# Graph layers on an 8192-node adjacency: two of eight half row blocks mapped by ScalarE, one store and one build moved

## The chip, the cores and the metric

The kernel runs on 1 core of one Trainium2 chip. The metric is the device time of one execution in microseconds (us). The kernel before takes 1481.63 us, the median of 3 runs (1478.43 to 1486.0).

## The reference, cut to what matters

The inputs are x (8192 x 64, float32) and adj (8192 x 8192, int32, its entries 0 or 1, 256 MiB), with the small weights of the second layer.

```python
# layer 0
h = maximum(layernorm(x), 0)
x = x + (adj == 1) @ h + h
# layer 1
h = maximum(layernorm(x), 0)
wh = h @ W
e = leaky_relu((wh @ a_src)[:, None] + (wh @ a_dst)[None, :], 0.01)
out = x + softmax(where(adj > 0, e, -1e9), axis=1) @ wh + bias
```

adj is used twice, and all of it is needed for layer 0 before layer 1 can end. The kernel reads it from memory once and keeps it in SBUF as bits for layer 1.

## The kernel before

**Layer 0** is a loop of 16 turns, numbered 0 to 15 here. A turn takes four row blocks of 128 rows, as eight half row blocks (128 x 4096 numbers, 2 MB) that are numbered r = 0 to 7. Each half block passes through five engines:

- SyncE loads it in two quarters of 1 MB into a ring of four quarter buffers `adj_in` (L385). The load of a quarter waits until the quarter four before it has been reduced (semaphore `clamped`, L384), and the loads are issued strictly in order.
- VectorE reduces it, `clamp`: max with 0 and min with 2, from int32 to fp8, into one of two buffers `clamped_adj` (L446). It waits for the landing, and for TensorE's `pack` of the half block two before.
- TensorE packs it, `pack`: 32 matmuls with a constant matrix of powers of four turn 8 rows into one 16-bit number (L626).
- ScalarE moves the packed numbers to SBUF as `0xAAAA - sum`, `evacuate` (L769). Each pair of bits holds 2 minus the value, whatever its block.
- VectorE makes a 0/1 mask of it, `unpack` (L458), and every second half block it stores the bits for layer 1, `keep` (L467, L469). TensorE multiplies the mask with the three bf16 parts of h, `multiply` (L640). After the second half of a row block ScalarE copies the sum, `copy_sum` (L778), and GpSimd adds it to the row block, `add_sum` (L952 to L955).

The order on every engine is written out by hand in its `body(turn, pairs)`, in steps r = 0 to 7. In step r TensorE does `pack(r + 1)`, then `multiply(r)`; VectorE does `clamp(r + 1)`, then `unpack(r)`; ScalarE does `evacuate(r + 1)`, then, after odd r, `copy_sum(r)`. Between these stand the steps of the layer norm and of the projection of the four row blocks of the turn before (`centre` r = 1, `scale` r = 2, `turn_h` r = 3, `project` r = 4 (L657, L659), `take_wh` and `take_exps` r = 5). ScalarE stores the finished rows at r = 0 and loads the next rows of x at r = 6 (L851). GpSimd's `build` (L961 to L973) makes from `wh` and the exponentials the operands `gparts` of layer 1 for these four row blocks; it stands after `add_sum(2)` and ahead of `add_sum(3)`.

**Turns 5 to 12** also do a part of layer 1: for one earlier group of four row blocks a turn (`sup`), in two pairs (j = 0, 1) of row blocks, against the first 16 column blocks. ScalarE makes the signs (L817: pair 0 at r = 0 and 1, pair 1 at r = 2 and 3), VectorE spreads the bits (L317) and splits them (L569, L571: pair 0 at r = 0 and 2, pair 1 at r = 4 and 5), TensorE multiplies (L681: pair 0 at r = 3 and 4, pair 1 at r = 6 and 7), ScalarE copies the sums (r = 4 and 7), GpSimd adds them, `add_pair` (L979, L983: after `add_sum(2)` and after `add_sum(3)`), and ScalarE issues the store of the sums to memory (L831): pair 0 at r = 6, pair 1 at r = 8, that is, as the last of its turn. There is one buffer `pair_sums`, so `add_pair` waits for the landing of the store before it. The places are in

```python
MULTIPLY_AT, COPY_AT, STORE_AT, ADD_AT = ((3, 4), (6, 7)), (4, 7), (6, 8), (2, 3)
```

Below, P0 and P1 are the two pairs, and "the next turn's" steps carry a prime (0', 1', ...).

**Layer 1** then does the rest for 16 groups of four row blocks, with matmuls at L360, signs at L309 and masks at L341 and L344. The diff changes there the row of `partial_sums` that is read back.

Of the kernel before, what the change touches and what calls it, by code (L numbers as in the profile page):

```python
# [18 lines left out]
def gnn_two_layers(  # L19
# [46 lines left out]
    NE = 8  # L66
# [13 lines left out]
    with ctx:  # L80
# [18 lines left out]
        flag = sb("flag", [P, 1], I32)  # L99
        d_abs = sb("d_abs", [P, 2], F32)  # L100
# [3 lines left out]
        partial_dram = nc.dram_tensor("partial_sums", [NE, P, SUP * 2 * DE], F32, kind="Internal").ap()  # L104
# [14 lines left out]
        TWOS = 0xAAAA  # L119
# [99 lines left out]
        clamped, packed, evacuated = sem("clamped"), sem("packed"), sem("evacuated")  # L219
        unpacked, multiplied, kept = sem("unpacked"), sem("multiplied"), sem("kept")  # L220
# [39 lines left out]
        MULTIPLY_AT, COPY_AT, STORE_AT, ADD_AT = ((3, 4), (6, 7)), (4, 7), (6, 8), (2, 3)  # L260
# [107 lines left out]
        with nc.Block() as block:  # L368
            @block.sync
            def _(sp):  # L370
                for k in range(2):
                    sp.dma_start(x_all[:, k], x_rows[:, k * HALF:(k + 1) * HALF, :]).then_inc(x_in[k], 16)

                def body(turn, pairs=()):
                    if pairs:
                        sup, j = pairs[0]
                        sp.wait_ge(s_stored, pairs[-1][0] * 16 + 32)
                        sp.wait_ge(pair_signs, done(sup * 2 + j))
                    for n, (sup, j) in enumerate(pairs):
                        sp.dma_start(pair_s[:, n, :], s_pairs[sup, j].broadcast_to([P, 2 * P])  # L380
                                     ).then_inc(pair_s_in, 16)
                    for m in range(4 * NB):

                        sp.wait_ge(clamped, done(turn * (4 * NB) + m + 1 - 4))  # L384
                        sp.dma_start(adj_in[:, m % 4, :],  # L385
                                     adj_rows[turn * NB + m // 4, :, (m % 4) * QUART:(m % 4 + 1) * QUART]
                                     ).then_inc(adj_landed[m % 4], 16)
                turns(sp, body)

                for s in range(2):  # L390
                    sp.wait_ge(kept, done(T - 1 + s))
                    load_s(sp, s, s)
                sp.wait_ge(x1_stored, 16 * NS)
                sp.wait_ge(wh_stored, 16 * NS + 16)
                sp.wait_ge(s_stored, 16 * NS + 16)

            @block.vector
            def _(dve):
# [121 lines left out]
                def body(turn, pairs=()):  # L520
# [4 lines left out]
                    for r in range(2 * NB):  # L525
                        if r < 2 * NB - 1:
                            if not (first(turn) and r == 0):
                                clamp(turn, r + 1)
                        elif not last_turn(turn):
                            clamp(turn + 1, 0)  # L530
# [85 lines left out]
            def _(pe):  # L616
# [4 lines left out]
                def pack(turn, r):  # L621
                    n = turn * (2 * NB) + r
                    pe.wait_ge(clamped, done(n * 2 + 2))
                    wait_apart(pe, evacuated, done(n + 1 - 2))
                    for t in range(HALF):
                        last = nc.tensor.matmul(psum[:, r % 2, t * W4:(t + 1) * W4],  # L626
                                                clamped_adj[:, r % 2, t, :], pack4[:, :], start=True, stop=True)
                    last.then_inc(packed, 1)
# [43 lines left out]
                def multiply_pair(sup, j, half):  # L672

                    u = sup * 2 + j
                    if half == 0:
                        pe.wait_ge(pair_copied, done(u))
                        wait_apart(pe, pair_masks, u + 1)
# [57 lines left out]
            def _(act):  # L735
                for s in (evacuated, sum_copied, dev_ready, h1_t_ready, s_copied, exp_ready, signs_ready, first_copied,
                          pair_signs, pair_copied):
                    act.sem_inc(s, HEAD)
# [24 lines left out]
                def evacuate(turn, r):  # L763
# [6 lines left out]
                                         psum[:, r % 2, :], ACT.Copy, scale=-1.0, bias=float(TWOS)  # L770
                                         ).then_inc(evacuated, 1)

# [56 lines left out]
                def store_pair(sup, j):  # L829
                    act.wait_ge(pair_added, done(sup * 2 + j + 1))  # L830
                    act.dma_start(partial_dram[sup][:, j * 4 * DE:(j + 1) * 4 * DE],  # L831
                                  pair_sums.rearrange("p n d -> p (n d)")).then_inc(pair_stored, 16)

                def body(turn, pairs=()):
                    sup = turn - 1
                    for r in range(2 * NB):
# [10 lines left out]
                        if r % 2 == 1:  # L847
                            copy_sum(turn, r)
                        if r == 6 and not last_turn(turn):
# [15 lines left out]
                    pair_steps(pairs, 2 * NB)  # L865
# [6 lines left out]
                def pair_steps(pairs, r):  # L872
                    for n, (sup, j) in enumerate(pairs):
# [3 lines left out]
                        if r == STORE_AT[n]:  # L877
                            store_pair(sup, j)

                for stage, k in ((0, 0), (1, 0), (0, 1)):  # L880
                    norm_early(stage, k)
                evacuate(0, 0)
                for stage, k in ((2, 0), (1, 1), (3, 0)):
                    norm_early(stage, k)
                turns(act, body)
# [14 lines left out]
            def _(pool):  # L900
# [4 lines left out]
                pool.sem_inc(pair_added, HEAD)  # L905

                link(nc.gpsimd.memset(pack4[:, :], 0.0))
# [67 lines left out]
                def add_pair(sup, j):  # L975
# [6 lines left out]
                    wait_apart(pool, pair_stored, u * 16 + 16)  # L982
# [8 lines left out]
                def between():  # L991

                    pool.wait_ge(pair_stored, 2 * NE * 16 + 16)
# [4 lines left out]
                def body(turn, pairs=()):  # L998
# [5 lines left out]
                    for r in range(NB):  # L1004
                        add_sum(turn, r)
                        add_pairs(pairs, r)
                        if r == (3 if last_turn(turn) else 2) and not first(turn):
                            build(turn - 1)
# [30 lines left out]
        with nc.Block() as block:  # L1039
            @block.sync  # L1040
            def _(sp):
                general = sp.value_load(flag[0:1, 0:1], min_val=0, max_val=1)
                with sp.If(general == 0):
# [3 lines left out]
                    def load_partial(s, par):  # L1047
                        sp.dma_start(partial_back[:, par], partial_dram[s]).then_inc(partial_in[par], 16)
# [267 lines left out]
```

## Time and profile before

| | us |
|---|---|
| median of 3 runs (lowest, highest) | 1481.63 (1478.43, 1486.0) |
| the profiled execution, its own time | 1481.88 |
| its span, first to last instruction | 1480.1 |
| turns 1 to 4 | 81.2 to 255.0 |
| turns 5 to 12, with the pairs | 255.0 to 699.8 |
| turns 13 to 15 | 699.8 to 830.0 |
| what follows, layer 1 for nearly all of it | 830.0 to 1480.1 |

The mean granted TensorE clock is 0.940. Over the span TensorE is busy 85%, VectorE 77%, ScalarE 58% and GpSimd 25%. A turn is counted here from the start of its first `evacuate` (L769) to that of the next turn. To read the profile one goes from the span in 40 slices to the turns one by one, and then to one turn's timeline: the limits differ between the turns without pairs, those with pairs, and layer 1.

### The profile page before, as it was taken

To read this page: it belongs to the slowest core of one execution; us is meant where nothing else is said; L and a number is where in the kernel's file an instruction comes from. 1 tells how busy PE (TensorE), PEld (TensorE's weight loads), DVE (VectorE), ACT (ScalarE), POOL (GpSimd) and SP (SyncE) were. 2 spreads that over 40 slices of the span, in tenths; PEclk is the share of its full clock that TensorE was granted. 3 is DMA by queue.
4 is the path that set the end of the run, shared out by engine and by line. 5 is a ranking of instruction groups with operands and counts; after the bars stand their busy time and mean duration, and the time that the engine had idled before them with its cause. 6 is when DMAs were issued, how large, how long until landed. Compare 5 with 4: busy or idle time off the path is not lost. (4 is left out here: it accounts for less than half of the span.)

```text
span 1480.1 us, 43307 instructions
## 1 busy us (share of the span) xinstructions
PE 1264.7 (85%) x16613; PEld 1218.5 (82%) x16613; DVE 1146.1 (77%) x2248; ACT 857.1 (58%) x1519; POOL 368.3 (25%) x485
## 2 busy tenths in 40 slices
PE   0677887869779769779778799999999999999997
PEld 0677777868778669769767799999999999999997
DVE  7888888978788678788799666777787766676664
ACT  3222222533543534534212688999989999898992
POOL 3225454254154153253354220000000000000000
PEclk9899999989899889889899899999999999999999
DMA  7799999989789779888999201000010000000000
GB/s 251 296 388 399 417 390 401 354 315 344 283 329 350 259 299 341 304 322 326 351 399 417 84 5 52 23 21 21 21 35 17 9 8 16 16 16 16 2 8 10
DMA packets 77457, 293.06 MB, mean 198 GB/s; under 512 B 31264, under 2 KB 41504, under 8 KB 44592
## 3 DMA queue, kind: packets, MB, share of 16 engines
q1 hardware_dynamic: 55456, 283.17, 50.4%
q10 hardware_dynamic: 21904, 8.51, 2.1%
q8 instruction: 72, 1.18, 0.3%
q14 instruction: 25, 0.20, 0.0%
HBM read 283.20 MB, written 8.45 MB: 197 GB/s over the span
## 5 line engine op out<-in xcount | busy, mean ns | idle before, releaser
L360 PE MATMUL psum<-gparts,arena 128*128 128x195 bf16 x7168 | 620.3, 248 | 9.6 <-issue 9.6
L360 PEld LDWEIGHTS psum<-gparts,arena 128*128 128x128 fp8e4 x7168 | 617.5, 98 | 12.1 <-issue 10.9
L309 ACT ACTIVATE arena<-arena,d_col 128x512 int8<-128x512 f32 x896 | 554.2, 709 | 50.3 <-DVE arena L341 47.9
L640 PE MATMUL psum<-arena 128*128 128x192 bf16 x4096 | 411.3, 266 | 69.9 <-DVE arena L458 63.9
L640 PEld LDWEIGHTS psum<-arena 128*128 128x128 fp8e4 x4096 | 377.3, 106 | 81.6 <-issue 73.5
L446 DVE TENSOR_SCALAR arena<-arena 128x2048 fp8e4<-128x2048 int32 x256 | 327.0, 1308 | 41.8 <-DMA arena<-adj 36.1
L769 ACT ACTIVATE arena<-psum 128x512 uint16<-128x512 f32 x128 | 75.7, 592 | 294.0 <-PE psum L626 212.7
L626 PEld LDWEIGHTS psum<-pack,arena 128*128 128x128 fp8e4 x4096 | 115.9, 96 | 123.0 <-issue 121.4
L626 PE MATMUL psum<-pack,arena 128*128 128x16 bf16 x4096 | 122.1, 169 | 109.9 <-DVE arena L446 109.5
L458 DVE TENSOR_SCALAR arena<-arena 128x512 uint16<-128x512 uint16 x512 | 157.2, 369 | 40.5 <-ACT arena L769 40.5
L341 DVE TENSOR_TENSOR arena<-arena 128x2048 uint16<-128x2048 uint16 x112 | 139.2, 1243 | 51.3 <-ACT arena L309 45.1
L317 DVE TENSOR_SCALAR arena<-words 128x512 uint16 (+1 forms) x448 | 97.9, 293 | 95.9 <-PE psum L360 91.3
L1296 POOL TENSOR_TENSOR arena<-arena,bias_b 128x256 f32<-128x256 f32 x16 | 20.6, 1287 | 517.3 <-DMA arena<-x_rows 490.0
L344 DVE TENSOR_TENSOR arena<-arena 128x2048 uint16<-128x2048 uint16 x112 | 142.1, 1269 | 3.8
L681 PE MATMUL psum<-gparts,words 128*128 128x195 bf16 x1024 | 94.7, 250 | 10.7 <-DVE words L571 10.7
L778 ACT ACTIVATE arena<-psum 128x192 f32<-128x192 f32 x64 | 21.1, 330 | 142.4 <-PE psum L640 142.4
L952 POOL TENSOR_TENSOR arena<-arena 128x64 f32<-128x64 f32 x64 | 30.8, 481 | 277.5 <-ACT arena L778 272.7
L681 PEld LDWEIGHTS psum<-gparts,words 128*128 128x128 fp8e4 x1024 | 89.4, 98 | 12.3 <-issue 11.9
L945 POOL TENSOR_TENSOR arena<-arena 128x256 f32<-128x256 f32 x48 | 53.0, 1105 | 139.7 <-DMA x_rows<-arena 108.1
L817 ACT ACTIVATE words<-gparts,d_col 128x256 int8<-128x256 f32 x128 | 52.7, 493 | 3.6 <-issue 2.6
L817 ACT ACTIVATE gparts<-gparts,d_col 128x256 int8<-128x256 f32 x128 | 52.6, 496 | 0.0
L317 DVE TENSOR_SCALAR words<-words 128x256 uint16 x128 | 29.0, 299 | 22.7 <-PE psum L681 22.7
(107 smaller groups left out, 732.2 us busy)
## 6 DMA issues: line engine op xcount, KB each, us to landing
arena<-adj SPq DMA_DIRECT2D x256, 1024.0 KB, 7.9
arena<-s_row SPq DMA_DIRECT2D x16, 256.0 KB, 3.3
partial_sums<-gparts ACTq DMA_DIRECT2D x16, 130.0 KB, 8.0
arena<-partial_sums SPq DMA_DIRECT2D x8, 260.0 KB, 2.7
arena<-x ACTq DMA_DIRECT2D x16, 128.0 KB, 18.1
x_rows<-arena ACTq DMA_DIRECT2D x16, 128.0 KB, 6.9
wh_rows<-arena ACTq DMA_DIRECT2D x16, 128.0 KB, 13.1
gparts<-s_row SPq DMA_DIRECT2D x16, 128.0 KB, 4.4
```

Source lines behind the costliest of these rows:

```text
L309: last = nc.scalar.activation(sign[:, h % 2, k, :], s_rows[:, par, :], ACT.Sign, bias=d_col[:, t:t + 1])
L317: last = nc.vector.tensor_scalar(e16[m], w16, by, 0x4040, op, ALU.bitwise_and)
L341: nc.vector.tensor_tensor(l16, e16, g16, ALU.bitwise_and).then_inc(low_ready, 1)
L344: nc.vector.tensor_tensor(e16, e16, l16, ALU.bitwise_xor).then_inc(masks_ready, 1)
L360: last = nc.tensor.matmul(psum[:, 4 * par + b, g * 3 * DE:(g + 1) * 3 * DE], m[:, slot, (h % 2) * HC + k, b * P:(b + 1) * P].bitcast(FP8), ...
L446: nc.vector.tensor_scalar(clamped_adj[:, r % 2, q * HALF // 2:(q + 1) * HALF // 2, :].rearrange("p t i -> p (t i)"), adj_in[:, 2 * (r % 2) ...
L458: last = nc.vector.tensor_scalar(m16[:, :, k, :], words4[:, r % 4, :, :], 6 - 2 * k, 0x4040, ALU.logical_shift_left, ALU.bitwise_and)
L626: last = nc.tensor.matmul(psum[:, r % 2, t * W4:(t + 1) * W4], clamped_adj[:, r % 2, t, :], pack4[:, :], start=True, stop=True)
L640: last = nc.tensor.matmul(psum[:, bank, 0:3 * D], m8[:, t, :], h_parts[:, tt, :, :].rearrange("p c d -> p (c d)"), start=(tt == 0), stop=( ...
L681: last = nc.tensor.matmul(psum[:, 2 + b, g * 3 * DE:(g + 1) * 3 * DE], m[:, t, b * P:(b + 1) * P].bitcast(FP8), gparts[:, t, g, :, :].rear ...
L769: nc.scalar.activation(words4[:, r % 4, :, :].rearrange("p t w -> p (t w)"), psum[:, r % 2, :], ACT.Copy, scale=-1.0, bias=float(TWOS)).th ...
L817: last = nc.scalar.activation(pair_sign[j][:, t, :], pair_s[:, n, :], ACT.Sign, bias=d_col[:, t:t + 1])
```

## The change

Three things are changed.

1. Two of the eight half row blocks, r = 5 and 7, are no longer reduced by VectorE. ScalarE reduces them with `Sign(adj - 1)`, to -1, 0 or 1 (`compare`), in two instructions of 128 x 2048 with the bias from a column `minus_one`. Their `evacuate` subtracts from 0x5555 in place of 0xAAAA, so that the bits come out the same. `compare(r + 2)` stands in step r of ScalarE's order, behind `evacuate(r + 1)` and `copy_sum(r)`, for r = 3 and 5. What waited for `clamped` waits for `clamped` or `compared`.
2. The second pair's store moves from the end of its turn (r = 8) to r = 1 of the next turn, behind that turn's second half of P0's signs. The first pair's store moves from r = 6 to r = 7. Turn 5 stores a row of zeros that nothing reads, and the store of the last pair stands behind turn 12.
3. GpSimd's `build` moves behind `add_sum(3)` and `add_pair` of P1, to the end of the turn.

```diff
-        partial_dram = nc.dram_tensor("partial_sums", [NE, P, SUP * 2 * DE], F32, kind="Internal").ap()
+        partial_dram = nc.dram_tensor("partial_sums", [NE + 1, P, SUP * 2 * DE], F32, kind="Internal").ap()
-        TWOS = 0xAAAA
+        TWOS, ONES = 0xAAAA, 0x5555
-        MULTIPLY_AT, COPY_AT, STORE_AT, ADD_AT = ((3, 4), (6, 7)), (4, 7), (6, 8), (2, 3)
+        MULTIPLY_AT, COPY_AT, STORE_AT, ADD_AT = ((3, 4), (6, 7)), (4, 7), (7, 1), (2, 3)
+        COMPARED = (5, 7)
+        CLAMPED = tuple(r for r in range(2 * NB) if r not in COMPARED)
+        def reduced(turn, r):
+            kinds, s = (COMPARED, compared) if r in COMPARED else (CLAMPED, clamped)
+            return s, turn * (2 * len(kinds)) + 2 * kinds.index(r)
...
-                        sp.wait_ge(clamped, done(turn * (4 * NB) + m + 1 - 4))
+                        if m < 4:
+                            s, n = reduced(turn - 1, m // 2 + 2 * NB - 2)
+                        else:
+                            s, n = reduced(turn, m // 2 - 2)
+                        sp.wait_ge(s, done(n + m % 2 + 1))
...
-                            if not (first(turn) and r == 0):
+                            if not (first(turn) and r == 0) and r + 1 not in COMPARED:
                                 clamp(turn, r + 1)
...
-                    pe.wait_ge(clamped, done(n * 2 + 2))
+                    s, k = reduced(turn, r)
+                    pe.wait_ge(s, done(k + 2))
...
+                        pe.wait_ge(g_built, done(CT // SUP))
                         wait_apart(pe, pair_masks, u + 1)
...
-                                         psum[:, r % 2, :], ACT.Copy, scale=-1.0, bias=float(TWOS)
+                                         psum[:, r % 2, :], ACT.Copy, scale=-1.0, bias=float(ONES if r in COMPARED else TWOS)
                                          ).then_inc(evacuated, 1)
+                def compare(turn, r):
+                    n = turn * (2 * NB) + r
+                    act.wait_ge(packed, done(n + 1 - 2))
+                    for q in range(2):
+                        wait_apart(act, adj_landed[2 * (r % 2) + q], (turn * NB + (r // 2 + 1)) * 16)
+                        nc.scalar.activation(
+                            clamped_adj[:, r % 2, q * HALF // 2:(q + 1) * HALF // 2, :].rearrange("p t i -> p (t i)"),
+                            adj_in[:, 2 * (r % 2) + q, :], ACT.Sign, bias=minus_one[:, :], saturate=False
+                            ).then_inc(compared, 1)
...
-                    act.dma_start(partial_dram[sup][:, j * 4 * DE:(j + 1) * 4 * DE],
+                    act.dma_start(partial_dram[sup + 1][:, j * 4 * DE:(j + 1) * 4 * DE],
...
                         if r % 2 == 1:
                             copy_sum(turn, r)
+                        if r + 2 in COMPARED:
+                            compare(turn, r + 2)
...
-                    pair_steps(pairs, 2 * NB)
...
                         if r == STORE_AT[n]:
-                            store_pair(sup, j)
+                            store_pair(sup - j, j)
...
-                turns(act, body)
+                def between():
+                    store_pair(NE - 1, 1)
+                turns(act, body, between)
...
-                    wait_apart(pool, pair_stored, u * 16 + 16)
+                    wait_apart(pool, pair_stored, u * 16 + 32)
...
                         add_sum(turn, r)
                         add_pairs(pairs, r)
-                        if r == (3 if last_turn(turn) else 2) and not first(turn):
-                            build(turn - 1)
+                    if not first(turn):
+                        build(turn - 1)
```

The rest of the diff sets up `minus_one` and zeros in `pair_sums` (two GpSimd memsets at the start), the semaphore `compared`, and reads row `s + 1` of `partial_sums` back in layer 1.

## Rows read from the trace of the kernel before

**Rows 1.** The page: DMA share over the span in 40 slices.

```profile
DMA  7799999989789779888999201000010000000000
```

**Rows 2.** Windows: length, busy PE PEld DVE ACT POOL, PEclk, DMA share, GB/s.

```profile
81.20:255.00 173.80, 138.29 (x2104) 127.18 (x2102) 148.07 (x289) 46.06 (x81) 77.14 (x102) 0.91 1.01 398
255.00:305.00 50.00, 45.40 (x657) 43.00 (x658) 45.38 (x95) 23.58 (x52) 18.15 (x26) 0.93 0.97 358
305.00:699.80 394.80, 318.39 (x4582) 300.18 (x4580) 316.45 (x645) 170.00 (x372) 154.92 (x211) 0.90 0.84 314
699.80:830.00 130.20, 104.23 (x1554) 95.90 (x1552) 110.57 (x222) 35.91 (x66) 55.16 (x75) 0.91 0.92 365
830.00:1480.10 650.10, 625.15 (x7210) 621.07 (x7207) 461.45 (x918) 561.47 (x930) 38.65 (x42) 0.98 0.07 17
```

**Rows 3.** Waits in turns 6 to 12: total us, times, longest us.

```profile
ACT arena L769 <- issue: 71.9, 7, 13.0
PE psum L640 <- DVE arena L458: 40.8, 19, 7.5
DVE arena L458 <- ACT arena L769: 35.5, 7, 7.5
```

**Rows 4.** Timeline, all engines, end of turn 7 and start of turn 8.

```profile
413.40 2.22 POOL L961 TENSOR_TENSOR g_full<-arena 128x260 f32<-128x260 f32 x2
...
423.76 0.31 POOL L952 TENSOR_TENSOR arena<-arena 128x64 f32<-128x64 f32 x1
...
428.60 0.34 ACTq L831 DMA_DIRECT2D partial_sums<-gparts  x1
429.45 0.60 ACT L769 ACTIVATE arena<-psum 128x512 uint16<-128x512 f32 x1 [8.16 <-issue]
...
430.08 0.90 DVE L458 TENSOR_SCALAR arena<-arena 128x512 uint16<-128x512 uint16 x4 [3.14 <-ACT arena L769]
```

**Rows 5.** Timeline, all engines, the middle of turn 8.

```profile
441.29 1.22 DVE L569 TENSOR_TENSOR words<-words 128x2048 uint16<-128x2048 uint16 x1 [1.17 <-ACT words L817]
...
443.69 2.35 DVE L446 TENSOR_SCALAR arena<-arena 128x2048 fp8e4<-128x2048 int32 x2
...
446.67 0.94 PE L626 MATMUL psum<-pack,arena 128*128 128x16 bf16 x32
...
447.47 2.80 PE L640 MATMUL psum<-arena 128*128 128x192 bf16 x32
...
450.30 0.33 ACT L778 ACTIVATE arena<-psum 128x192 f32<-128x192 f32 x1 [1.98 <-PE psum L640]
450.54 2.91 PE L681 MATMUL psum<-gparts,words 128*128 128x195 bf16 x32
...
453.61 1.18 DVE L317 TENSOR_SCALAR words<-words 128x256 uint16 x8 [2.64 <-PE psum L681]
...
456.82 1.01 PE L657 MATMUL psum<-arena,w_cat 64*1 64x512 f32 x2
...
457.76 1.10 PE L659 MATMUL psum<-w_cat,arena 64*128 64x66 f32 x8
```

**Rows 6.** Groups by line, turn 0: ScalarE on 2048 numbers a partition.

```profile
L755 ACT ACTIVATE gparts<-gparts 128x2048 f32<-128x2048 f32 x2 | 3.8, 1902 | 8.4 <-DVE gparts L419 8.4
```

**Rows 7.** One line of layer 1, ScalarE with a bias column: ns min/median/max.

```profile
L309 ACT ACTIVATE arena<-arena,d_col x896: 704/707/726, 825.5 to 1449.9; 128x512 int8<-128x512 f32 x180
```

**Rows 8.** The page's DMA issues: count, KB each, median us to landing.

```profile
arena<-adj SPq DMA_DIRECT2D x256, 1024.0 KB, 7.9
...
arena<-partial_sums SPq DMA_DIRECT2D x8, 260.0 KB, 2.7
arena<-x ACTq DMA_DIRECT2D x16, 128.0 KB, 18.1
```

**Rows 9.** TensorE's timeline in turn 4: a wait, and what follows it.

```profile
226.26 0.94 PE L626 MATMUL psum<-pack,arena 128*128 128x16 bf16 x32 [2.78 <-DVE arena L446]
227.06 4.46 PE L640 MATMUL psum<-arena 128*128 128x192 bf16 x32
```

More of the change, by code:

```diff
@@ L99, in gnn_two_layers @@
         flag = sb("flag", [P, 1], I32)
+        minus_one = sb("minus_one", [P, 1], F32)
         d_abs = sb("d_abs", [P, 2], F32)
@@ L219, in gnn_two_layers @@
         clamped, packed, evacuated = sem("clamped"), sem("packed"), sem("evacuated")
+        compared = sem("compared")
         unpacked, multiplied, kept = sem("unpacked"), sem("multiplied"), sem("kept")
@@ L735, in _ @@
             def _(act):
-                for s in (evacuated, sum_copied, dev_ready, h1_t_ready, s_copied, exp_ready, signs_ready, first_copied,
+                for s in (evacuated, compared, sum_copied, dev_ready, h1_t_ready, s_copied, exp_ready, signs_ready, first_copied,
                           pair_signs, pair_copied):
@@ L877, in pair_steps @@
                         if r == STORE_AT[n]:
-                            store_pair(sup, j)
+                            store_pair(sup - j, j)
                 for stage, k in ((0, 0), (1, 0), (0, 1)):
                     norm_early(stage, k)
+                act.wait_ge(consts_ready, 1)
                 evacuate(0, 0)
@@ L904, in _ @@
                 pool.sem_inc(g_built, HEAD)
-                pool.sem_inc(pair_added, HEAD)
+                nc.gpsimd.memset(pair_sums, 0.0).then_inc(pair_added, HEAD)
+                nc.gpsimd.memset(minus_one[:, :], -1.0)
                 link(nc.gpsimd.memset(pack4[:, :], 0.0))
@@ L991, in between @@
                 def between():
-                    pool.wait_ge(pair_stored, 2 * NE * 16 + 16)
+                    pool.wait_ge(pair_stored, 2 * NE * 16 + 32)
                 LINKS = 3 + 2 * NB + 5
@@ L1047, in load_partial @@
                     def load_partial(s, par):
-                        sp.dma_start(partial_back[:, par], partial_dram[s]).then_inc(partial_in[par], 16)
+                        sp.dma_start(partial_back[:, par], partial_dram[s + 1]).then_inc(partial_in[par], 16)
                     def rows(s, par, lo, more=True, partial=False):
```

## The prediction, on record before the changed kernel ran

> **What bounds the kernel now.** I read the page's slices first [rows 1]. The DMA engines are full in the first 22 of 40 slices, with a dip in the middle, and nearly idle afterwards. So layer 0 is one regime, or two, and layer 1 another. Nothing of the change runs in the second: of its 650.1 us TensorE is busy 625, and only a row number changes there. All that follows is about layer 0.
>
> Cut into turns [rows 2], the dip is turns 6 to 12: 394.8 us, 56.4 a turn, at a DMA share of 0.84. Turns 1 to 4 and 13 to 15 take 173.8 + 130.2 = 304.0, 43.4 a turn, at about 400 GB/s: a quarter of 1.05 MB each 2.6 us, so 16 of them need 42. **The turns without pairs wait for memory.** In turns 6 to 12 no engine is full: TensorE has 45.5 us of work a turn (318.4 / 7), VectorE 45.2, ScalarE 24.3.
>
> What stops them, the list of waits says [rows 3]: ScalarE stands for 71.9 us ahead of 7 evacuations, with no engine named, and that passes on: VectorE waits 35.5 us for these 7, and TensorE 40.8 for VectorE's masks, in 19 waits. One turn's timeline shows why [rows 4]. GpSimd builds from 413.40 to 423.76, then adds the last row block and the pair (4.8 us until the store); ScalarE can issue P1's store at 428.60 only, and everything behind it in its order, `evacuate(1)` first, stands for 8.16 us, and VectorE's mask behind it for 3.14. Turn 5 begins without such a store, and takes 50.0.
>
> **The change, part by part.** Times are counted as a ring: from the end of `copy_sum(3)` in one turn of pairs to the same point in the next.
>
> *Store and build.* The store of P1 no longer stands ahead of `evacuate(1')`, nor the build of 10.4 us ahead of the adds. What is late next is what the ring says. The build, its nine operations, now stands behind `add_pair` and ahead of GpSimd's next rows and `add_sum(0')`. It ends 44 us into the ring below (`pack(0')` 25.2, `multiply(7)` and its copy 3.1, adds 4.8, build 10.4), and what stands behind it is first asked for by `copy_sum(5')`, at 64: 20 us of cover, and without it ScalarE would stand there. Its sharing with VectorE moves from `unpack(7)` to `spread` into the next turn's first steps; I count that as even, and 0 to 1.5 us a turn as its bound. P1's store moves past `evacuate(1')`, `evacuate(2')`, the row store's DMA and P0's signs; P0's store past the copies of P1 and of the last sum (rival B). The extra store of zeros, two memsets and TensorE's constant wait for `g_built` lie beside the loads; under 1 us in all.
>
> *Two half blocks to ScalarE.* The trace has no such instruction. 2048 numbers of float32 take 1.90 [rows 6]; with a bias column 512 take 0.707, of which the 896 rows overlap a little [rows 7]. A quarter lies between 1.9 and 4 x 0.707 = 2.8, a half block between 3.7 and 5.7. I take the nearer row, 2.0 for the first quarter and 1.9 for the second: 3.9, against 2.35 on VectorE [rows 5]. That is 7.8 us a turn on an engine with 24 of 56 in use. But `compare(5)` waits behind `copy_sum(3)`, so behind `multiply(3)`, where VectorE's `clamp(5)` ran beside it; and `pack(5)` stands ahead of `multiply(4)` on TensorE. So both compares come to lie on the path, beside nothing of TensorE's own but one pair product each. Queued behind `compare(5)` on ScalarE are a copy, eight signs of 256 numbers (each between half of 0.707 and 0.707 [rows 7]) and `evacuate(5)`: its mask comes 8.8 to 11.7 us into the ring, and `multiply(5)` asks for it at 10.6. I take 0 for that, and 1.1 a turn as its bound. Behind `compare(7)` stand the exponentials and `evacuate(7)`, which `multiply(7)` asks for 7.6 us later; I take that as cover enough.
>
> *The ring in a turn of pairs* [rows 4, 5]: `compare(5)` 3.9. Then TensorE's `pack(5)` 0.94, `multiply(4)` 2.80, `project` 2.04, `pack(6)` 0.94, `multiply(5)` 2.80: 9.5. `copy_sum(5)` 0.33 and `compare(7)` 3.9: 4.2. `pack(7)` 0.94, `multiply(6)` 2.80, P1's second product 2.91, `pack(0')` 0.94: 7.6. `evacuate(0')` 0.60, `unpack(0')` 0.90, spread 1.18, `clamp(2')` 2.35: 5.0. From `unpack(1')` to the end of `copy_sum(3')` I take the stretch as it stands, 430.08 to 450.63: 20.55. Sum 50.8. Where one TensorE group follows another they overlap by 0.15 (`multiply` at 447.47 starts inside `pack`), seven times; hand-overs between engines cost about 0.1, six times: **50.4**. Turns 6 to 12 give 7 x (50.4 - 56.4) = -42.0; turn 5, which had no store ahead of it, +0.4.
>
> *A turn without pairs.* The ring goes through memory. `compare(7)` frees quarter buffers, so the next turn's second half block is loaded only after it. Empty, such a load takes 2.7 - 0.65 + 2.6 = 4.7 (260 KB took 2.7, of which 0.65 at the rate above) [rows 8]; today the median is 7.9, three others being ahead of it, and so the clamp's time doesn't show. From that landing: three quarters on, half block 2 is in, 7.8, and clamped, 9.0. VectorE from `unpack(1)` to `clamp(4)`, 430.08 to 446.04 without the split and its wait (3.6) [rows 4, 5]: 12.4. `pack(4)`, `multiply(3)`, `copy_sum(3)`: 4.1. `compare(5)` 3.9. `pack(5)`, `multiply(4)`, `project`, `pack(6)`, `multiply(5)`, `copy_sum(5)`: 9.9, and 1.66 more, because TensorE then has waited over 4 us: in turns 1 to 5 and 13 to 15, after 8 of its 9 waits of 2.6 us or more ahead of a `pack`, the next `multiply` took 4.0 to 5.3 and not 2.80, most of it at 1.2 GHz and not at 2.4 [rows 9]. First quarter of `compare(7)` 2.0, load 4.7. Sum 47.6; with overlaps and hand-overs **47.3**, against 43.4. Six turns +23.4; turn 15, with no load behind it, +2; turn 0 between 0 and 4, I take 1.
>
> Sum: -42.0 + 0.4 + 23.4 + 2 + 1 = -15.2. The profiled execution's own time is 1481.88 (0.25 above the median), so **1467 us**. The compares' bounds move it by -5 to +45 (two a turn on 8 rings at -0.2 to +1.8 each, one and a half on 6).
>
> **The rivals.**
>
> *A, faster: the compares cost nothing.* If memory keeps ahead of them and TensorE has work beside them, turns without pairs stay at 43.4, and a turn of pairs is TensorE's own run from P0's second product to `pack(0')`, 22.9, with 5.0 and 20.55: 48.5, less overlaps 47.4. 7 x -9.0 and -2.6: 1416 us. For it: ScalarE is idle for more than half of a turn. Against it: `compare` stands behind `copy_sum` in an order that doesn't bend. 0.17.
>
> *B, no change: the wait comes back at r = 1.* P0's store is now issued one step after the load of x, which takes 18.1 us [rows 8], on the same queue. That load is issued some 20 us into the ring, and P1's store stands where P0's signs end and the split starts, at 30.3 + 11.2 = 41.5 [rows 4, 5]: if the store of P0 lands behind the load, and `add_pair` of P1 behind both, the median load just makes it. `evacuate(3')` comes next on ScalarE, and its mask only behind `clamp(4')`, 4.7 us later. A load of 27 us would make ScalarE stand 7 us, 2 beyond that slack, in eight turns: 1483 us. For it: a DMA share that rises with shorter turns. Against it: half as long again is a lot. 0.12.
>
> *C, slower: TensorE runs the ring at its lower clock.* Each compare makes TensorE wait, and [rows 9] show what a wait does to the next group. If all of the ring's `multiply`s slow by 1.66 us (four in a turn of pairs, two more in the others), that is 8 x 6.6 + 6 x 3.3 = 73 us; half of it gives 1504 us. From 0.3 of it on the kernel is slower than before. For it: 8 of 9 waits. Against it: in turns of pairs the wait is only about 1 us, since a pair product lies beside it. 0.21.
>
> The Trainium skill has a rule against the change (ScalarE: Activation LUTs, Rules for kernel authors): max, min and add belong on VectorE, which is the faster one per element. The trace agrees, 2.35 us against 2 x 1.9 for a half block [rows 5, 6]; the same page (What ACT_TABLE_LOAD costs) gives 280 ns and 0.833 ns a number with a bias column, 1.99 us here, by which the sum is the same; no run here shows it with int32 yet.
>
> **How the numbers follow.** A measurement of this kernel tells 0.5% from no change, 7.4 us: faster is below 1474, slower above 1489. The forecast has 0.50, its own range 1450 to 1486, some 0.7 of it below 1474. With A that makes faster 0.53, same 0.26 (B and the rest of the forecast), slower 0.21 (C). The range goes from 1424, into A, to 1500, into C and the upper bound of the compares.
>
> **What would show it.** Right: no wait of ScalarE ahead of `evacuate(1)`; turns of pairs near 50; TensorE waiting before `pack(5)` and `pack(7)` with `compared` as the releaser; turns without pairs at 46 to 48, their DMA share below 1, and a gap in the landings behind `compare(7)`. Wrong: a compare far from 2 us; ScalarE standing ahead of P1's store (B); turns without pairs still at 43 (A); a granted clock in layer 0 below 0.85 (C).

## The result, and the profile after

The changed kernel takes 1532.28 us, the median of 4 runs (1529.91 to 1535.78), against 1483.01 for the kernel before in the same job: 1.035 times as long, interval 1.031 to 1.038. The forecast of 1467 was on the wrong side of no change, and the time lies above its range. The profiled execution took 1535.78 us, with a span of 1534.0.

The windows of the kernel after, in the columns of [rows 2], are cut where its turns begin: turns 1 to 4, turn 5, turns 6 to 12, turns 13 to 15, and what follows. The last three are turns 13, 14 and 15 up to its last `evacuate`.

```profile
89.60:292.00 202.40, 142.92 (x2107) 131.84 (x2106) 126.67 (x272) 75.86 (x96) 61.32 (x93) 0.87 0.88 339
292.00:345.50 53.50, 44.02 (x658) 41.56 (x656) 39.58 (x89) 31.05 (x57) 20.60 (x28) 0.94 0.90 338
345.50:717.90 372.40, 313.93 (x4580) 293.95 (x4578) 282.63 (x616) 221.38 (x399) 147.01 (x210) 0.94 0.87 332
717.90:883.40 165.50, 115.02 (x1568) 105.81 (x1566) 96.17 (x210) 58.23 (x78) 50.57 (x80) 0.80 0.75 286
883.40:1534.00 650.60, 624.25 (x7197) 620.45 (x7194) 461.48 (x918) 561.54 (x930) 38.43 (x42) 0.99 0.06 17
...
717.90:776.70 58.80, 39.08 (x530) 35.94 (x528) 33.02 (x69) 18.43 (x25) 17.80 (x28) 0.77 0.77 289
776.70:831.10 54.40, 39.18 (x529) 35.82 (x527) 32.58 (x68) 17.65 (x23) 16.36 (x26) 0.81 0.81 318
831.10:878.40 47.30, 31.76 (x465) 29.15 (x464) 27.20 (x59) 17.15 (x23) 16.40 (x26) 0.84 0.71 271
```

The gain that was forecast is there in turns 6 to 12, but half of it: 372.4 us where [rows 2] have 394.8. Everywhere else layer 0 is longer. Turns 1 to 4 take 202.4 where they took 173.8, at 339 GB/s in place of 398 and a DMA share of 0.88 in place of 1.01: the DMA engines are no longer full. VectorE waits longer for landings all the same, 29.7 us in these four turns where it waited 17.2, since the next turn's second half block is loaded only behind `compare(7)`: in turn 3 the first half of that compare ends at 233.12, the load is issued at 233.29 and lands at 238.01. Turns 13 to 15 take 160.5 up to the last `evacuate`, where they took 125.2, and turn 0 takes 65.5 in place of 57.0. The granted clock of turns 13 to 15 is 0.80 where it was 0.91, which is below the 0.85 that the prediction named as a sign of rival C; in turns 1 to 4 it is 0.87, in turns 6 to 12 it is 0.94.

The waits of the kernel after in turns 6 to 12, in the columns of [rows 3]:

```profile
POOL gparts L1017 <- DMA partial_sums<-gparts: 43.3, 7, 10.8
DVE arena L460 <- DMA arena<-adj: 39.8, 30, 3.6
...
PE psum L641 <- ACT arena L795: 18.0, 14, 1.5
DVE arena L472 <- ACT arena L785: 14.6, 12, 2.1
ACT words L844 <- POOL arena L989: 13.7, 7, 3.7
...
PE psum L655 <- DVE arena L472: 12.5, 16, 1.2
```

The 71.9 us of ScalarE ahead of seven evacuations are gone. VectorE's wait for `evacuate` falls from 35.5 to 14.6, TensorE's for the masks from 40.8 to 12.5. GpSimd's 43.3 us before `add_pair` of P1, where it waits for the store of P0, hold up none of ScalarE's evacuations here, but the build stands behind them and starts some 6 us a turn later for it. New are 18.0 us of TensorE waiting for `compare` (L795), 1.3 at a time and twice a turn, as foreseen, and 39.8 us of VectorE waiting for landings, which was not. The same wait is 2.7 us in the kernel before, and the forecast's ring of a turn of pairs has no term for it.

The timeline of the kernel after, turn 3, a turn without pairs:

```profile
195.98 1.23 DVE L460 TENSOR_SCALAR arena<-arena 128x2048 fp8e4<-128x2048 int32 x1 [1.42 <-DMA arena<-adj]
...
197.12 1.77 DVE L472 TENSOR_SCALAR arena<-arena 128x512 uint16<-128x512 uint16 x4
...
198.06 1.35 POOL L1005 TENSOR_TENSOR g_full<-g_full,gparts 128x260 f32<-128x260 f32 x2 [0.19 <-POOL gparts L1001]
...
203.34 2.83 DVE L460 TENSOR_SCALAR arena<-arena 128x2048 fp8e4<-128x2048 int32 x2
203.45 1.64 POOL L979 TENSOR_TENSOR arena<-arena 128x256 f32<-128x256 f32 x1 [0.26 <-DMA x_rows<-arena]
...
209.33 2.48 DVE L460 TENSOR_SCALAR arena<-arena 128x2048 fp8e4<-128x2048 int32 x2
...
215.84 0.33 ACT L805 ACTIVATE arena<-psum 128x192 f32<-128x192 f32 x1 [1.98 <-PE psum L655]
216.06 3.88 ACT L795 ACTIVATE arena<-arena,minus_one 128x2048 fp8e4<-128x2048 int32 x2
...
220.09 0.94 PE L641 MATMUL psum<-pack,arena 128*128 128x16 bf16 x32 [3.85 <-ACT arena L795]
...
220.89 4.45 PE L655 MATMUL psum<-arena 128*128 128x192 bf16 x32
...
230.90 0.33 ACT L805 ACTIVATE arena<-psum 128x192 f32<-128x192 f32 x1 [1.67 <-PE psum L655]
...
231.13 1.99 ACT L795 ACTIVATE arena<-arena,minus_one 128x2048 fp8e4<-128x2048 int32 x1
...
235.16 1.00 PE L641 MATMUL psum<-pack,arena 128*128 128x16 bf16 x32 [4.29 <-ACT arena L795]
```

Both compares lie on the path: `copy_sum` (L805) ends, `compare` (L795) begins, and TensorE stands still for 3.85 and 4.29 us until `pack` (L641) can start. The size is as forecast, 3.88 for a half block. So is the order of events in the ring. What differs is VectorE's run, from `unpack(1)` at 197.12 to the end of `clamp(4)` at 211.81: 14.7 us, where the forecast has 12.4. GpSimd's build (L995 to L1007, here its L1005) and its next rows (L979) run beside it, and `unpack` (L472) takes 1.77 in place of 0.90, the clamps (L460) 2.83 and 2.48 in place of 2.35.

The timeline of the kernel after, the step from turn 12 to turn 13:

```profile
720.66 9.69 ACTq L858 DMA_DIRECT2D partial_sums<-gparts  x2
...
729.33 0.65 POOL L1017 TENSOR_TENSOR gparts<-gparts 128x260 f32<-128x260 f32 x1 [4.85 <-DMA partial_sums<-gparts]
...
730.62 0.60 ACT L785 ACTIVATE arena<-psum 128x512 uint16<-128x512 f32 x1 [9.78 <-POOL gparts L1017]
...
732.71 4.78 PE L655 MATMUL psum<-arena 128*128 128x192 bf16 x32 [7.92 <-DVE arena L472]
```

ScalarE issues the store of P0 at 720.66, and the store of the last pair stands right behind it, since no turn with pairs follows. It waits for `add_pair` (L1017), which waits 4.85 us for the store of P0 to land. `evacuate(1)` (L785) waits 9.78 us behind that, and TensorE 7.92. This is the wait that the change takes out of the other turns, left in one place.

### The profile page after: what moved, and what is told of

Its sections match the earlier page's. It is cut to its first block and busy times, and to the rows that moved or that the text cites. A ratio compares the mean times of both kernels' runs of the same rounds, so it can differ in the third digit from the quotient of the medians.

```text
span 1534.0 us, 43316 instructions
## 1 busy us (share of the span) xinstructions
PE 1276.7 (83%) x16613; PEld 1227.9 (80%) x16613; DVE 1068.0 (70%) x2184; ACT 975.7 (64%) x1583; POOL 340.6 (22%) x487
## 5 line engine op out<-in xcount | busy, mean ns | idle before, releaser
L370 PE MATMUL psum<-gparts,arena 128*128 128x195 bf16 x7168 | 620.5, 248 | 13.1 <-issue 10.6
L370 PEld LDWEIGHTS psum<-gparts,arena 128*128 128x128 fp8e4 x7168 | 617.9, 98 | 15.4 <-issue 14.3
L655 PE MATMUL psum<-arena 128*128 128x192 bf16 x4096 | 425.7, 271 | 39.9 <-DVE arena L472 36.2
L655 PEld LDWEIGHTS psum<-arena 128*128 128x128 fp8e4 x4096 | 389.8, 108 | 51.1 <-issue 42.0
L460 DVE TENSOR_SCALAR arena<-arena 128x2048 fp8e4<-128x2048 int32 x192 | 246.3, 1303 | 103.3 <-DMA arena<-adj 96.3
L641 PE MATMUL psum<-pack,arena 128*128 128x16 bf16 x4096 | 122.6, 170 | 186.8 <-DVE arena L460 100.3
L641 PEld LDWEIGHTS psum<-pack,arena 128*128 128x128 fp8e4 x4096 | 115.8, 97 | 202.5 <-issue 201.0
L785 ACT ACTIVATE arena<-psum 128x512 uint16<-128x512 f32 x128 | 75.7, 591 | 239.8 <-PE psum L641 228.4
L472 DVE TENSOR_SCALAR arena<-arena 128x512 uint16<-128x512 uint16 x512 | 146.5, 348 | 86.7 <-ACT arena L785 86.6
L986 POOL TENSOR_TENSOR arena<-arena 128x64 f32<-128x64 f32 x64 | 36.9, 577 | 437.2 <-ACT arena L805 432.4
L795 ACT ACTIVATE arena<-arena,minus_one 128x2048 fp8e4<-128x2048 int32 x64 | 124.2, 1991 | 0.0
L805 ACT ACTIVATE arena<-psum 128x192 f32<-128x192 f32 x64 | 21.2, 331 | 130.0 <-PE psum L655 130.0
L844 ACT ACTIVATE words<-gparts,d_col 128x256 int8<-128x256 f32 x128 | 52.7, 494 | 16.5 <-POOL arena L989 16.5
L979 POOL TENSOR_TENSOR arena<-arena 128x256 f32<-128x256 f32 x48 | 45.3, 943 | 32.0 <-DVE arena L451 13.7
```

The lines of the kernel that those rows point to most:

```text
L370: last = nc.tensor.matmul(psum[:, 4 * par + b, g * 3 * DE:(g + 1) * 3 * DE], m[:, slot, (h % 2) * HC + k, b * P:(b + 1) * P].bitcast(FP8), ...
L460: nc.vector.tensor_scalar(clamped_adj[:, r % 2, q * HALF // 2:(q + 1) * HALF // 2, :].rearrange("p t i -> p (t i)"), adj_in[:, 2 * (r % 2) ...
L472: last = nc.vector.tensor_scalar(m16[:, :, k, :], words4[:, r % 4, :, :], 6 - 2 * k, 0x4040, ALU.logical_shift_left, ALU.bitwise_and)
L655: last = nc.tensor.matmul(psum[:, bank, 0:3 * D], m8[:, t, :], h_parts[:, tt, :, :].rearrange("p c d -> p (c d)"), start=(tt == 0), stop=( ...
L795: nc.scalar.activation(clamped_adj[:, r % 2, q * HALF // 2:(q + 1) * HALF // 2, :].rearrange("p t i -> p (t i)"), adj_in[:, 2 * (r % 2) + ...
L844: last = nc.scalar.activation(pair_sign[j][:, t, :], pair_s[:, n, :], ACT.Sign, bias=d_col[:, t:t + 1])
```

## The experiments

Nine kernels ran behind the changed one, and the seventh once more (e10). The table gives the turns of each profiled execution in us, counted as before (turn 15 up to its last `evacuate`), and the median of the runs with its ratio to the kernel before in the same job. What follows layer 0 is 654.5 to 656.6 us everywhere.

| kernel | 0 | 1–4, each | 5 | 6–12, each | 13 | 14 | 15 | median | ratio (95%) |
|---|---|---|---|---|---|---|---|---|---|
| before | 57.0 | 43.4 | 50.0 | 56.4 | 45.8 | 41.9 | 37.6 | 1481.63 | |
| after | 65.5 | 50.6 | 53.5 | 53.2 | 58.7 | 54.4 | 47.2 | 1532.28 | 1.035 (1.031–1.038) |
| e1_no_compare | 56.9 | 44.2 | 53.0 | 50.3 | 50.8 | 44.8 | 39.0 | 1453.11 | 0.980 (0.977–0.983) |
| e2_compare_alone | 65.9 | 49.4 | 54.2 | 58.2 | 51.8 | 50.9 | 43.9 | 1553.90 | 1.049 (1.046–1.051) |
| e3_build_early | 65.1 | 48.9 | 52.7 | 53.3 | 55.3 | 49.8 | 42.4 | 1514.66 | 1.023 (1.020–1.026) |
| e4_compare_first | 59.5 | 47.1 | 51.7 | 49.8 | 56.9 | 47.8 | 41.6 | 1468.32 | 0.992 (0.989–0.995) |
| e5_store_alone | 56.8 | 43.4 | 51.3 | 51.5 | 47.7 | 41.2 | 39.1 | 1448.48 | 0.976 (0.971–0.982) |
| e6_build_by_turn | 56.6 | 43.6 | 54.2 | 50.2 | 48.6 | 42.0 | 39.1 | 1444.13 | 0.973 (0.967–0.979) |
| e7_last_store | 57.1 | 42.9 | 50.2 | 50.8 | 42.9 | 43.1 | 37.0 | 1436.94 | 0.969 (0.963–0.974) |
| e8_compare_earlier | 58.4 | 44.8 | 53.3 | 49.7 | 50.8 | 44.7 | 39.5 | 1451.37 | 0.978 (0.971–0.984) |
| e9_all | 57.5 | 43.8 | 52.5 | 49.2 | 42.0 | 40.3 | 39.4 | 1434.53 | 0.969 (0.967–0.972) |
| e10_again (e7) | 55.8 | 43.4 | 52.1 | 50.5 | 41.9 | 41.9 | 37.1 | 1436.80 | 0.970 (0.967–0.973) |

**The two halves of the change, each alone.** The first keeps the moves of store and build and leaves all eight half blocks to VectorE:

```diff
-        COMPARED = (5, 7)
+        COMPARED = ()
```

> The changed kernel with all eight half row blocks clamped by VectorE again, the store and the build left where the change puts them. Theory (the compares cost, the two moves gain): turns without pairs back at about 43.5 us and waiting for memory, turns of pairs at 49 to 50 (the ring without compares, 48.5, and some sharing with GpSimd), so 1430 to 1445 us. Rival (the moves cost: the build now lies beside VectorE's first steps of every turn): turns without pairs stay at 46 or more, 1465 us or more.

Measured: 1453.11 us. Turns 1 to 4 are back at 44.2: the moves alone cost them 0.8 us each, and the rest of their loss comes only with the compares. The time is 8 us above the expected range. Turn 13 takes 5.0 us more than in the kernel before (50.8 against 45.8); there the last store makes ScalarE stand for 11.41 us ahead of `evacuate(1)`.

The second is the kernel before with the compares, and with stores and build where they were (the core of its difference to the kernel after):

```diff
-        MULTIPLY_AT, COPY_AT, STORE_AT, ADD_AT = ((3, 4), (6, 7)), (4, 7), (7, 1), (2, 3)
+        MULTIPLY_AT, COPY_AT, STORE_AT, ADD_AT = ((3, 4), (6, 7)), (4, 7), (6, 8), (2, 3)
...
-                    if not first(turn):
-                        build(turn - 1)
+                        if r == (3 if last_turn(turn) else 2) and not first(turn):
+                            build(turn - 1)
```

> The kernel before with the two compares alone; store and build as before. Theory (each compare stands behind copy_sum, so behind multiply, and empties the queue of loads): turns without pairs at 48 to 51, turns of pairs at 57 to 59 with the 8 us stall still in them, 1530 to 1550 us. Rival (the slower turns come from the moved build beside VectorE, the compares are cheap): turns without pairs at 44 to 45, 1485 to 1495 us.

Measured: 1553.9 us, 4 above the expected range; the turns, 49.4 and 58.2, lie inside theirs. The waits of this kernel in its turns 6 to 12, ScalarE alone:

```profile
ACT arena L785 <- PE psum L641: 64.9, 20, 7.0
ACT arena L785 <- issue: 64.2, 7, 10.2
```

The wait ahead of `evacuate(1)` is still there, 64.2 us in 7, and the compares come on top. So the moves gain 28 us without the compares (1481 to 1453) and 22 with them (1553.9 to 1532), and the compares cost 72 us beside the old store (1481 to 1553.9) and 79 beside the new one: beside the moves they cost 7 us more.

**Why a turn without pairs takes 51 and not 47.** The build goes back behind `add_sum(2)`, and the rest of the change stays:

```diff
-                    if not first(turn):
-                        build(turn - 1)
+                        if r == (3 if last_turn(turn) else 2) and not first(turn):
+                            build(turn - 1)
```

> The changed kernel with the build back behind the third add, compares and stores as in the change. Theory (VectorE's run from unpack(1) to clamp(4) took 14.7 us and not 12.4 because GpSimd builds beside it): that run back near 12.5, turns without pairs at 49 instead of 51.2, turns of pairs near 52, 1500 to 1515 us. Rival (sharing with GpSimd is even, the run is long for another reason): turns without pairs stay at 51, 1525 us or more.

Measured: 1514.66 us, turns 1 to 4 at 48.9. Turns of pairs stay at 53.3, a little above what was expected. The waits of the changed kernel in turns 1 to 4:

```profile
PE psum L641 <- ACT arena L795: 32.6, 8, 4.3
...
PE psum L641 <- DVE arena L460: 22.3, 8, 4.9
```

and of this one:

```profile
PE psum L641 <- ACT arena L795: 32.6, 8, 4.3
...
PE psum L641 <- DVE arena L460: 15.0, 9, 2.8
```

TensorE waits just as long for the compares, 4.1 us each. It waits 7.3 us less for VectorE's clamps, 1.8 a turn, and that is the difference of the turns, 50.6 to 48.9. The timeline of turn 3 of this kernel shows the run of VectorE:

```profile
193.89 1.14 DVE L472 TENSOR_SCALAR arena<-arena 128x512 uint16<-128x512 uint16 x4
...
198.24 2.36 DVE L460 TENSOR_SCALAR arena<-arena 128x2048 fp8e4<-128x2048 int32 x2
...
202.67 2.83 DVE L460 TENSOR_SCALAR arena<-arena 128x2048 fp8e4<-128x2048 int32 x2
```

From `unpack(1)` at 193.89 to the end of `clamp(4)` at 205.50 it is 11.6 us, against 14.7 with the build beside it. In e1, which has the late build and no compares, the run is 14.1 to 14.3 us in turns 2 to 4 too, and yet these turns take 44.5 on the mean: it is on the ring with the compares that the longer run costs. The early build is worth most at the end: turns 13 to 15 take 147.5 us here and 160.3 in the changed kernel.

**The place of the compare.** `compare` goes one line up, ahead of `copy_sum`, so that it no longer waits for `multiply(r)`:

```diff
-                        if r % 2 == 1:
-                            copy_sum(turn, r)
                         if r + 2 in COMPARED:
                             compare(turn, r + 2)
+                        if r % 2 == 1:
+                            copy_sum(turn, r)
```

> The changed kernel with each compare ahead of copy_sum in ScalarE's order instead of behind it. Theory (the place costs: behind copy_sum the compare waits for the multiply): each compare starts some 2.2 us earlier, turns without pairs at 46.5 to 48, turns of pairs at 50 to 51, 1475 to 1500 us. Rival (the price of the compare itself costs, 3.9 us for a half block wherever it stands): within 10 us of the changed kernel, 1522 us or more.

Measured: 1468.32 us, 7 below the expected range and a little below the kernel before (0.992, 0.989 to 0.995). One line of order is worth 64 us. Turn 3 of this kernel:

```profile
202.10 3.88 ACT L795 ACTIVATE arena<-arena,minus_one 128x2048 fp8e4<-128x2048 int32 x2
...
205.88 0.32 ACT L805 ACTIVATE arena<-psum 128x192 f32<-128x192 f32 x1
...
206.12 0.94 PE L641 MATMUL psum<-pack,arena 128*128 128x16 bf16 x32 [1.41 <-ACT arena L795]
...
206.93 2.80 PE L655 MATMUL psum<-arena 128*128 128x192 bf16 x32
```

The compare takes the same 3.88 us, but TensorE waits 1.41 of them and not 3.85, and the `multiply` behind takes 2.80 and not 4.45. For the second compare of this turn it waits 2.29 and not 4.29, but the `multiply` behind that one still takes 4.45.

Then still one step earlier, right behind `evacuate(r + 1)` and for `r + 3`:

```diff
+                        if r + 3 in COMPARED:
+                            compare(turn, r + 3)
                         pair_copies(pairs, r)
...
-                        if r + 2 in COMPARED:
-                            compare(turn, r + 2)
```

> The changed kernel with each compare one step earlier still, right behind evacuate(r - 2) of its half block, where its buffer is free. Theory (what costs is when the compare starts, not that ScalarE does it): turns without pairs at 44 to 46 us (the late build stays), turns of pairs at 49 to 50, 1450 to 1468 us. Rival (the 3.9 us on ScalarE cost in any place, now because evacuations and signs queue behind them): turns without pairs at 47 or more, 1470 us or more.

Measured: 1451.37 us, as much as without any compare (1453.11). The waits in its turns 1 to 4:

```profile
ACT arena L795 <- DMA arena<-adj: 28.0, 14, 4.8
...
PE psum L641 <- ACT arena L795: 7.3, 5, 2.1
```

Now the compare waits for the landing, and TensorE waits for it for 7.3 us in place of 32.6. The two compares of a turn cost nothing measurable as work: the loss was their place.

**What the moves are worth when the rest is put right.** The store moved, without compares, and the build early everywhere (`COMPARED = ()` and the edit of e3):

> The moved stores alone: all eight half blocks clamped by VectorE, the build where the kernel before has it. Theory (the store at the turn's end is what stood in the way; the late build lengthens VectorE's run in every turn): turns without pairs as before, 43.4 us on the mean of turns 1 to 4, turns of pairs at 49 to 51, 1440 to 1455 us. Rival (without the late build the third add comes late and the row store at r = 0 makes ScalarE stand instead): turns of pairs at 53 or more, 1465 us or more.

Measured: 1448.48 us, turns without pairs 43.4 as before, turns of pairs 51.5, just above what was expected. Then the build early in turns without pairs and last in those with pairs:

```diff
+                        if r == (3 if last_turn(turn) else 2) and not first(turn) and not pairs:
+                            build(turn - 1)
...
-                    if not first(turn):
-                        build(turn - 1)
+                    if pairs:
+                        build(turn - 1)
```

> As the run without compares, but the build is early in the turns without pairs and late in the turns of pairs. Theory (late it costs only where VectorE's run is the limit): turns 1 to 4 about 43.4 us a turn against 44.2 without compares, turns 14 and 15 some 2 us shorter each, turns of pairs unchanged at 50.3: 1441 to 1448 us. Rival: no difference to the run without compares, 1453 us.

Measured: 1444.13 us, turns 6 to 12 at 50.2. Turn 14 is shorter than in e1 as expected (42.0 against 44.8), turn 15 is not (39.1 against 39.0). The intervals of this ratio overlap with those of e5 and of e1, so a gain by the place of the build is not shown in kernels without the compares. Then also the store of the last pair, at r = 1 of turn 13 like the others and not between the turns:

```diff
+                        if store_last and r == STORE_AT[1]:
+                            store_pair(NE - 1, 1)
...
-                turns(act, body, between)
+                body(T0 + NE, store_last=True)
+                with act.Fori(T0 + NE + 1, TURNS - 1) as turn:
+                    body(turn)
```

> As the run with the build by turn, and the last pair's store stands at r = 1 of turn 13 and not ahead of that turn. Theory (ScalarE still stands some 9 us ahead of turn 13's evacuate(1), for the add of the last pair, which waits for the landing of the store before it): turn 13 falls from about 50 us to 42 to 44, 1434 to 1440 us. Rival (that wait lies beside the loads): within 3 us of the run with the build by turn.

Measured: 1436.94 us, turn 13 at 42.9 in place of 48.6. Here `evacuate(1)` of turn 13 goes ahead, and the store of the last pair follows at 670.90:

```profile
661.14 0.34 ACTq L858 DMA_DIRECT2D partial_sums<-gparts  x1
...
661.78 0.60 ACT L785 ACTIVATE arena<-psum 128x512 uint16<-128x512 f32 x1 [0.45 <-PE psum L641]
...
670.90 0.35 ACTq L858 DMA_DIRECT2D partial_sums<-gparts  x1
```

**Both together.** e7 with the compares at the place of e8:

> The run with the last store at r = 1, and the compares added in their earliest place. Theory (early compares are hidden beside other work, and what VectorE is spared is hardly on the path): turns of pairs 0.5 to 1 us shorter than without compares (49.7 against 50.3 to 50.8 so far), turns without pairs 0 to 1 us longer, 1430 to 1440 us, not more than 0.5% from the run without compares. Rival (two half blocks less on VectorE free the path once the other stalls are gone): below 1428 us.

and e7 once more, in the same job:

> The run with the last store at r = 1 once more, without compares, beside the one with them on the same chip: 1437 us again, within 0.3%.

Measured: 1434.53 us (6 runs) and 1436.80 (6 runs), ratios 0.969 (0.967 to 0.972) and 0.970 (0.967 to 0.973). Both beat both kernels. Between them there is no difference that can be told: at the best of the three places tried the compares gain nothing measurable on the whole. The turns of pairs are 1.3 us shorter with them (49.2 against 50.5, one profile each), and the other turns and layer 1 give two thirds of that back.

## Why the prediction was wrong

What the compares do was told rightly, and so was the wait that the moved store takes away. Four steps of the sum failed, all to the same side. The ring of a turn without pairs, 47.3, counted GpSimd's build beside VectorE as even, and it measured 51.2. Turns 13 to 15 were counted like turns 1 to 4, with no term for the last pair's store. The ring of a turn of pairs, 50.4, was too short by 2.8, which is not due to the compares. And turn 0 was put at 1 us. Against the sum's own 1466.7, the profiled execution is 69.1 us longer:

| stretch | forecast | measured | short by |
|---|---|---|---|
| turn 0 | +1 | +8.4 | 7.4 |
| turns 1 to 4 | +15.6 | +28.6 | 13.0 |
| turn 5 | +0.4 | +3.5 | 3.1 |
| turns 6 to 12 | −42.0 | −22.4 | 19.6 |
| turns 13 to 15 | +9.8 | +35.3 | 25.5 |
| layer 1 and the rest | 0 | +0.5 | 0.5 |

Cut by e1, the two halves missed about as much each. The moves alone were worth 28 us, where rival A's sum, which takes the compares at nothing, has 65.6. The compares cost 79 us, where the forecast and rival A's time are 51 apart.

*The compares.* Their duration (3.9 forecast, 3.88 measured), their lying on the path, and the wait passed on to the loads were right. The Trainium skill (ScalarE: Activation LUTs, What ACT_TABLE_LOAD costs) gives 1.99 us for one instruction of 2048 numbers with a bias column, stated there for fp32 and bf16; the trace agrees with int32 too, 1.99.

*The turn without pairs, 47.3.* It measured 51.2 in turns 2 to 4. "VectorE from `unpack(1)` to `clamp(4)`" is 14.7 and not 12.4, because "its sharing with VectorE ... I count that as even" fails. In busy time the sharing is even: in turns 6 to 12 VectorE has 282.6 us, and 316.5 [rows 2] less fourteen clamps of 2.35 would be 283.6. In place it is not even: the build now stretches VectorE on the ring. e3 shows 1.7 us a turn for that. The bound of 0 to 1.5 went with the ring of a turn of pairs; the sum of this ring had none. A second term, the landing, was right for the first quarter (4.8 us from issue, in turn 3) and short for the second: it landed 3.7 us after the first, at 190.6, where the sum spaces all quarters by 2.6. That was 1.1 us in this turn. Some 0.5 of the 3.9 stays open.

The Trainium skill (SBUF — State Buffer, SBUF: two separate sides) says that VectorE, in a mode that uses two ports or with two inputs in SBUF, and GpSimd lock each other out of a pair of ports that they share, for a whole instruction. The trace agrees that they slow each other, by 0.48 us for the pair of clamps at 203.34 (2.83 against 2.35); whether it is a lock, and which mode the clamp runs in, no run here tells.

*Turns 13 to 15.* They were counted like turns 1 to 4, so what is short there is short here too. The build's place weighs more in them: with the early build of e3 they are 12.8 us shorter, half of the 25.5. Two more things are missing. One is turn 13's store: there was no term for the last pair's store, which stands "behind turn 12" in the change's own description. The kernel without compares loses 5.7 us by it (e6 to e7, turn 13). The other is a part of rival C. Four multiplies of turn 14, from the timeline of the kernel after:

```profile
787.33 4.45 PE L655 MATMUL psum<-arena 128*128 128x192 bf16 x32 [1.03 <-DVE arena L472]
...
796.11 5.28 PE L655 MATMUL psum<-arena 128*128 128x192 bf16 x32 [0.41 <-DVE arena L472]
...
810.00 5.28 PE L655 MATMUL psum<-arena 128*128 128x192 bf16 x32
...
825.96 4.25 PE L655 MATMUL psum<-arena 128*128 128x192 bf16 x32
```

The forecast has 1.66 us above 2.80 once a turn; these four are 8.1 above it together. The granted clock is 0.50 in the two of 5.28, which is 1.2 GHz, and 0.62 and 0.64 in the other two, partly 1.2 GHz and partly 2.4. The windows of all multiplies in turns 13 to 15, with their busy time after the length, before (L640) and after (L655):

```profile
699.80:830.00 130.20, 77.88 (x776) 71.69 (x774) 0.91 0.92 365
```

```profile
717.90:883.40 165.50, 89.50 (x790) 81.60 (x788) 0.80 0.75 286
```

That is 11.6 us more, where the sum has 5.0 for three turns. With the early build of e3 5.4 of it are gone, so this and the build's place are in part the same loss. In turns 1 to 4 the multiplies are busy for 107.86 us where it was 101.81, about what the 1.66 a turn makes. In turns 6 to 12 it is 174.22 where it was 178.33: there C did not happen, as the argument against it had it.

*The turn of pairs, 50.4.* It measured 53.2. In the ring from turn 9 to 10, the timeline of the kernel after shows where:

```profile
534.25 0.33 ACT L805 ACTIVATE arena<-psum 128x192 f32<-128x192 f32 x1 [2.94 <-PE psum L655]
...
565.31 1.34 DVE L472 TENSOR_SCALAR arena<-arena 128x512 uint16<-128x512 uint16 x4
...
586.93 0.33 ACT L805 ACTIVATE arena<-psum 128x192 f32<-128x192 f32 x1 [2.85 <-PE psum L655]
```

From the end of `copy_sum(3)`, 534.58, to `unpack(1')` it is 30.7 us, where the terms give 29.9, and 1.0 of it is VectorE waiting for a landing at 564.13. From there to the next `copy_sum(3')`, 587.26, it is 21.95, where "I take the stretch as it stands" has 20.55; `unpack(1')` alone takes 1.34 and not 0.90. Two of the seven turns, 6 and 7, have `multiply(6)` at 4.4 us besides. Over the seven turns the two parts are 31.4 and 21.8 on the mean. The price of the compares in this ring was right: the forecast stands 3.0 a turn above rival A's 47.4, and e1 to after is 50.3 to 53.2. It is the turn without them that was too short. e1's clamps wait 10.6 us for landings in these seven turns, and the kernel before only 2.7. The ring had no term for that; whether it is what makes e1's turns longer than 47.4 no run shows.

*Turn 0* has both compares in its order like every turn; 1 us was taken from "between 0 and 4", and it is 8.4, of which e4 takes away 6.0.

*The rivals.* A's thought, compares that cost nothing, holds once they stand where e8 has them; in the change's order it fell for the reason named against it. Of B, ScalarE standing for the last pair's store came at one place only, the end of turn 12. C came in part, in turns 13 to 15. The three were priced as alternatives to the forecast; here pieces of B and C came on top of it.

What stays open is why the stretch from `unpack(1')` to `copy_sum(3')` grew in the turns of pairs. It is 21.8 us on the mean of the seven turns, where the kernel before has 20.7. The compares are not needed for it, since e1 has 21.5 without them. With the early build of e3 it is 21.0, but its turns scatter from 19.9 to 22.8. There the other part of the ring is 32.3 and not 31.4, and so e3 leaves these turns at 53.3.

## What to carry to other kernels

Work moved to an idle engine costs its place in that engine's order, not its duration: the same two compares a turn cost 79 us behind a copy that waits for TensorE, and nothing measurable one step earlier. Work moved out of one wait comes to lie beside something else, so a cost of sharing that stays even in busy time must be counted again on the new path. And for a wait that a loop pushes into its next turn, look at the last turn, where there is no next one.

## What the runs showed of the hardware

- `Sign` of 2048 int32 numbers to fp8 with a bias column took 1.99 us, 3.88 for two in a row. Float32 numbers took 1.90 each in [rows 6].
- VectorE's `clamp` pair, 2.35 us alone, took 2.83 and 2.48 beside GpSimd's additions, and its four-part `unpack` 1.77 and not 0.90. From turn 1 of the kernel after on, the 87 single clamps that no GpSimd instruction overlaps all took 1.21 to 1.23 us; the longest of those beside one took 1.74.
- The wait of TensorE ahead of a group did not tell alone how long the group takes. After 3.85 us the `multiply` took 4.45 (turn 3 of the kernel after). After 1.41 us it took 2.80 (turn 3 of e4), and after 1.47 us 2.80 in turn 9 of the kernel after, but 4.39 in its turn 6. In turn 14, at a granted clock of 0.81, four of eight took 4.25 to 5.28.
